# Retention stage: three stack loads of both kinds for six of one, and the output row sums on GpSimd

### Which function is being tuned?

```python
q = jnp.einsum('bld,hde->bhle', query, W_Q)      # 16 heads of 32
k = jnp.einsum('bld,hde->bhle', key, W_K)
v = jnp.einsum('bld,hde->bhle', value, W_V)
q = _xpos(q, downscale=False)
k = _xpos(k, downscale=True)
sim = jnp.einsum('bhnd,bhsd->bhns', q, k) * _decay_mask(L, H)[None]
ret = jnp.einsum('bhns,bhsd->bhnd', sim, v)
mu = ret.mean(axis=-1, keepdims=True)
var = ret.var(axis=-1, keepdims=True)
ret = (ret - mu) / jnp.sqrt(var + GN_EPS)
ret = ret.transpose(0, 2, 1, 3).reshape(B, L, D)
gate = jax.nn.silu(query @ g_w.T + g_b)
return ret * gate @ out_w.T + out_b
```

### What does the change do?

`qkT_hi` and `qkT_lo` become slots 0, 2 and 1, 3 of one tile, in the order q high, q low, k high, k low. A stack block is then filled by three loads of 256 KB, one for each group of 32 partitions and of both kinds: (q high, k high), (q high, k low), (q low, k high). For block 0 the first of them waits for the high parts alone and the other two for the low parts. `out_sum` moves from VectorE (slots 0 and 2, after the causal mask) to GpSimd (slots 0 and 2, first in the slot).

```diff
--- before.py
+++ after.py
@@ -698,8 +698,8 @@
         xT_hi = sb("xT_hi", [P, C, T], F32R)
         xT_lo = sb("xT_lo", [P, C, T], F32R)
         k_rot = sb("k_rot", [P, TT, D])
-        qkT_hi = sb("qkT_hi", [P, 2, C, T], F32R)
-        qkT_lo = sb("qkT_lo", [P, 2, C, T], F32R)
+        qkT = sb("qkT", [P, 4, C, T], F32R)
+        qkT_hi, qkT_lo = qkT[:, 0::2], qkT[:, 1::2]
 
 
 
@@ -757,7 +757,7 @@
         K_SLOTS, Q_SLOTS, V_SLOTS, U_SLOTS, GATE_SLOTS = (0, 2), (3, 5), (6, 8), (12, 13), (10, 14)
 
         X_SLOT, TURN_SLOTS = 1, (10, 11, 12, 13)
-        STACK = 16 * 6
+        STACK = 16 * 3
 
         def all_steps(eng, step):
 
@@ -786,14 +786,15 @@
             def load_stack(hj, par, r, later=True):
 
                 n = 2 * hj + par
-                if r == 0:
-                    sp.wait_ge(s_qklo, 4 * n + 4)
                 if later or r >= 2:
                     sp.wait_ge(s_sc, 16 * n + C * (r - 1))
-                for kind, parts in enumerate(((qkT_hi, qkT_hi, qkT_lo), (qkT_hi, qkT_lo, qkT_hi))):
-                    for k, part in enumerate(parts):
-                        sp.dma_start(stack[S * k:S * (k + 1), kind, r % 2].bitcast(F32),
-                                     part[S * r:S * (r + 1), kind].bitcast(F32)).then_inc(s_stack[r], 16)
+                for k, parts in enumerate((qkT[:, 0::2], qkT[:, 0::3], qkT[:, 1:3])):
+                    if r == 0 and k == 0:
+                        sp.wait_ge(s_qkhi, 4 * n + 4)
+                    if r == 0 and k == 1:
+                        sp.wait_ge(s_qklo, 4 * n + 4)
+                    sp.dma_start(stack[S * k:S * (k + 1), :, r % 2].bitcast(F32),
+                                 parts[S * r:S * (r + 1)].bitcast(F32)).then_inc(s_stack[r], 16)
 
             sp.sem_inc(s_store, 16)
             load_ct(0, 0)
@@ -859,6 +860,12 @@
                 pool.tensor_tensor(heads(k_rot[:, t]), heads(k_rot[:, t]), dtab[:, 1, t].unsqueeze(2).broadcast_to([P, HEADS, S]),
                                    ALU.mult).then_inc(s_kdec, 1)
 
+            def out_sum(hj, par, k):
+
+                pool.wait_ge(s_rows, 8 * (2 * hj + par) + 7 + k)
+                cs = slice(2 * k, 2 * k + 2)
+                pool.tensor_tensor(ret[:, par, cs], ret[:, par, cs], low[:, cs], ALU.add).then_inc(s_ret, 1)
+
             def gated(hj, par, k):
                 m = 2 * hj + par
                 pool.wait_ge(s_rsq, 2 * m + k + 1)
@@ -895,6 +902,8 @@
             def step(hj, par, prev, here, proj):
                 i = 2 * hj + par
                 for s in range(HEADS):
+                    if prev and s in (0, 2):
+                        out_sum(*before(hj, par), s // 2)
                     if proj and s - 2 in K_SLOTS:
                         decay_k(*after(hj, par), K_SLOTS.index(s - 2))
                     if prev:
@@ -1073,12 +1082,6 @@
                 dve.wait_ge(s_shi, g + 1)
                 dve.tensor_tensor(sT_lo[:, k], SB[k][:, 0:3 * P], sT_hi[:, k].bitcast(F32), ALU.subtract).then_inc(s_slo, 1)
 
-            def out_sum(hj, par, k):
-
-                dve.wait_ge(s_rows, 8 * (2 * hj + par) + 7 + k)
-                cs = slice(2 * k, 2 * k + 2)
-                dve.tensor_tensor(ret[:, par, cs], ret[:, par, cs], low[:, cs], ALU.add).then_inc(s_ret, 1)
-
             def widen_rstd(hj, par):
                 dve.wait_ge(s_root, 2 * hj + par + 1)
                 dve.tensor_copy(rstd.rearrange("p t (h s) -> p t h s", h=HEADS),
@@ -1128,8 +1131,6 @@
                         turned_lo(*after(hj, par), TURN_SLOTS.index(s - 1))
                     if here:
                         causal_scores(16 * i + s, s % 2)
-                    if prev and s == 0:
-                        out_sum(*before(hj, par), 0)
 
                     def between():
                         sim_lo(16 * i + s, s % 2)
@@ -1148,8 +1149,6 @@
                             rotate(*n, 2 + Q_SLOTS.index(s - 1), prev, between)
                     if prev:
                         b = before(hj, par)
-                        if s == 2:
-                            out_sum(*b, 1)
                         if s == 7:
                             widen_rstd(*b)
                         if s == 4 and not proj:
```

### Where does the old version spend its time?

One profiled execution on the slowest core, in us unless ns is written; L12 is line 12 of the kernel. 1 busy time (PEld: TensorE's weight loads), 2 busy tenths in 40 slices (PEclk: granted clock), 3 DMA queues, 4 the chain that ended last, 5 costly groups with the idle time before them and its releaser, 6 DMA issues. The chain is left out here.

```text
span 4339.7 us, 84545 instructions
## 1 busy us (share of the span) xinstructions
PE 4008.5 (92%) x26560; PEld 3524.1 (81%) x26560; DVE 3021.6 (70%) x7042; ACT 2708.5 (62%) x7408; POOL 2111.5 (49%) x2271
## 2 busy tenths in 40 slices
PE   5999999999999996999999999999959999999998
PEld 4888888888888875888888888888848888888887
DVE  5888888888888886677777777777744444444444
ACT  4777777777777763555555555555536666666665
POOL 5555655555555642444445444444434444444443
PEclk9999999999999998999999999999969999999999
DMA  3443334433344433344354444444420111111110
GB/s 106 100 102 87 87 89 105 106 91 87 87 100 107 98 82 114 100 126 113 102 134 106 103 131 104 111 124 104 119 90 33 36 41 44 36 36 36 41 44 32
DMA packets 156248, 379.23 MB, mean 87 GB/s; under 512 B 32212, under 2 KB 36948, under 8 KB 154388
## 3 DMA queue, kind: packets, MB, share of 16 engines
q1 hardware_dynamic: 156196, 378.58, 33.2%
HBM read 126.80 MB, written 50.86 MB: 41 GB/s over the span
## 5 line engine op out<-in xcount | busy, mean ns | idle before, releaser
L1634 DVE TENSOR_TENSOR e_diff<-e_recon_bank,e_xT 128x512 f32<-128x512 f32 x512 | 331.5, 687 | 594.8 <-PE e_recon_bank L47 586.3
L1586 ACT ACTIVATE e_diff<-e_diff,e_dcol 128x256 f32<-128x256 f32 x1024 | 508.5, 498 | 222.1 <-DVE e_diff L1634 222.1
L956 ACT ACTIVATE r_sT_hi<-r_scores 128x384 fp32r<-128x384 f32 x512 | 251.8, 492 | 528.4 <-DVE r_scores L1065 526.7
L373 ACT ACTIVATE a_prob<-a_scores,a_nmax 128x256 f32<-128x256 f32 x512 | 241.5, 472 | 289.6 <-DVE a_nmax L435 289.3
L442 DVE TENSOR_SCALAR a_prob<-a_prob,a_rden 128x256 f32<-128x256 f32 (+1 forms) x1024 | 393.7, 426 | 18.1
L45 PE MATMUL a_proj<-a_w_hi,a_xt_hi 128*128 128x512 f32 x768 | 322.4, 420 | 74.0 <-DVE a_w_lo L524 32.6
L1074 DVE TENSOR_TENSOR r_sT_lo<-r_scores,r_sT_hi 128x384 fp32r<-128x384 f32 x512 | 281.8, 550 | 144.5 <-ACT r_sT_hi L956 144.4
L307 POOL TENSOR_TENSOR a_rstd<-a_var,a_power 128x16 f32<-128x16 f32 x128 | 373.0, 2914 | 10.0
L1065 DVE TENSOR_TENSOR r_scores<-r_scores,r_mtab 128x256 f32<-128x256 f32 x512 | 218.0, 426 | 214.1 <-PE r_scores L1239 214.0
L1549 POOL TENSOR_TENSOR e_h_hi<-e_h,e_ones 128x256 fp32r<-128x256 f32 x256 | 158.8, 620 | 415.6 <-ACT e_h L1579 415.6
L45 PE MATMUL e_recon_bank<-e_h_hi,e_dec_hi 128*128 128x256 f32 x1024 | 294.5, 288 | 35.5 <-POOL e_h_lo L1551 35.4
(11 more groups left out here) (219 smaller groups left out, 14590.5 us busy)
## 6 DMA issues: line engine op xcount, KB each, us to landing
a_stack<-a_qkT_hi SPq DMA_DIRECT2D x512, 128.0 KB, 2.5
r_stack<-r_qkT_hi SPq DMA_DIRECT2D x512, 128.0 KB, 2.4
r_xbuf<-x SPq DMA_DIRECT2D x65, 512.0 KB, 5.5
a_stack<-a_qkT_lo SPq DMA_DIRECT2D x256, 128.0 KB, 2.5
r_stack<-r_qkT_lo SPq DMA_DIRECT2D x256, 128.0 KB, 2.4
a_xt_raw<-xT SPq DMA_DIRECT2D x33, 512.0 KB, 6.1
r_ct_raw<-ctxT SPq DMA_DIRECT2D x33, 512.0 KB, 4.7
a_xtok<-x SPq DMA_DIRECT2D x32, 512.0 KB, 7.3
```

Source lines behind the costliest of these rows:

```text
L373: act.activation(prob[:, slot, 0:2 * P], SB[slot % 2][:, 0:2 * P], ACT.Exp, bias=nmax[:, slot, 1:2], accum_out=den[:, slot, 1:2])
L956: act.activation(sT_hi[:, k], SB[k][:, 0:3 * P], ACT.Copy).then_inc(s_shi, 1)
L1586: last = act.activation(diff[:, k, c * T:(c + 1) * T], diff[:, k, c * T:(c + 1) * T], ACT.Square, bias=dcol[:, at:at + 1], accum_out=sq[:, ...
L1634: dve.tensor_tensor(diff[:, k], RB[k][:], xT[:, par, 2 * k:2 * k + 2].rearrange("p c t -> p (c t)"), ALU.subtract).then_inc(s_diff, 1)
```

### How long did it take before?

| what | us |
| --- | --- |
| median of three runs | 4343.99 |
| profiled execution: its own time | 4341.45 |
| its span | 4339.7 |
| stretch 2000 to 3000 us (all retention): TensorE busy | 964.56 |
| VectorE busy | 741.93 |
| ScalarE busy | 544.52 |
| GpSimd busy | 477.93 |
| granted TensorE clock, share of full | 0.98 |

### Faster or slower?

The kernel now needs 1.3% less time.

The changed kernel took 4285.69 us (median of four runs, 4284.86 to 4288.0) against 4342.99 us before (median of four runs), a ratio of 0.9868 (95% interval 0.9853 to 0.9883): 57.3 us less. The prediction was 4310 us in a range from 4290 to 4334. The direction was right, and the gain was 1.7 times as large as forecast.

The account below looks back on a forecast made before the run. TensorE was taken to bound the retention stage (964.56 us busy of 1000). Waits of 0.65 + 0.44 = 1.1 us an element, 34 us over 31 elements, gave 4344 - 34 = 4310 us, range 4290 to 4334.

Parts of the forecast that it names:

- the sum itself: Retention stage: 0.65 + 0.44 = 1.1 us saved per element, over 31 elements 34 us, from 4344 to 4310 us.
- the stack block: Head of every element: first score matmul waits 1.23 us for the last of six stack loads; 0.65 us gained.
- The waits, put at 34 us: TensorE's waits for the stack loads and for ScalarE's squares: 0.65 and 0.44 us an element, 34 us over 31.
- the squares: Before the variance matmuls TensorE waits 0.44 us for ScalarE's squares; they come about a microsecond earlier, so it should go.
- The new limit: After the scores, the K projection needs GpSimd's last low context split; it moves only about 0.65 us, the rest becomes waiting.
- the moved sum: Slot two: the sum held VectorE 0.99 us ahead of operations that ScalarE needs before its squares; GpSimd has slack.
- the sum of slot zero: Sum in slot zero, moved from VectorE to GpSimd: waits for nothing TensorE needs, so no gain was counted.
- The last load of the block: Stack block at the head of an element: last load lands about 1.2 us earlier, near 2403.0 in place of 2404.25.
- The reason given: Stack loads: half the DMA issues, and the high/high load starting before the low parts, leaving two 256 KB loads after them.
- The other side: Stack loads twice as large may land 5.5 us after issue, 0.6 us later than now: 4362 us; slower had chance 0.06.

### Why was the prediction right in its waits and wrong in its size?

The main cause of the 57.3 us is that two waits of TensorE in each element of the retention went, and that with one of them its clock stopped falling. An element took 45.25 us before, or 46.8 us when the clock fell to 1.2 GHz, as in 14 of 29; it takes 44.1 us after, and in none of the 29 does the clock fall. The waits are 29 x 1.16 = 33.6 us of it, the falls 14 x 1.55 = 21.7 us.

- The step that failed is the sum itself, 31 elements times the two waits: it counted the waits and took the clock as given. The profile before showed a granted clock of 0.98 in the stretch, and the prediction did not ask what the missing 0.02 was nor whether the change would touch it. It also took every element as 45.5 us, where they took 45.25 or 46.8 us, 46.0 us in the mean. The 0.02 was one stretch of 3.4 us at 1.2 GHz in about every second element, each time after a wait of 0.43 us and 1.93 us of variance matmuls of 16 columns. In every kernel with that wait the clock fell in the loop's elements (before: 14 of 29; new loads with the sums on VectorE: 6; changed kernel with a useless operation on VectorE: 16), and in every kernel without it, it did not (second sum on GpSimd, with five arrangements of loads and first sum: 0 of 29 each). The wait for the stack block, three times as long, brought no fall: with the sums moved and that wait of 1.22 us left in, the clock was 1.00. The length of an element does not decide it alone either: at 44.72 us with the wait the clock fell, at 44.63 and 44.80 us without it, it did not. Adding 21.7 us to the 34 us forecast would have given 4288 us.
- The Trainium skill, "TensorE: Matmul & The Clock Gate", Part 1 (The HAM clock gate), says that TensorE's clock has two levels and that which one is granted hangs on how busy the engine has been lately. The trace agrees: the windows show 1.00 or 0.50, and in the loop's elements half clock comes only after the thin stretch.
- The waits, put at 34 us: the total was right at 33.6 us, in part by luck, as its two terms missed in opposite directions. For the stack block the prediction took 0.65 us an element; measured were 0.53 us (elements of 45.25 against 44.72 us, with the new loads alone, 4314.4 us). It let the K projection start about 0.1 us after GpSimd's low split of the context, and in the traces it starts 0.23 us after it. For the squares it took their idle time, 0.44 us; measured were 0.62 us (45.25 against 44.63 us, with the sums on GpSimd alone, 4304.4 us). Where nothing is waited for, the variance matmuls start while the score matmul ahead of them still runs, 0.06 us after its start and not 0.65 us after it; the idle time leaves that overlap of 0.16 us out.
- The new limit was named rightly: the K projection, next after the first scores, cannot start before GpSimd's last low split of the context. The stack wait of 1.23 us went, and a wait of 0.60 us for that split came.
- That the moved sum matters because it held VectorE, and not for its own readiness, was right. With the sum left on GpSimd and a useless operation put on VectorE in its place, the kernel took 4350.7 us: ScalarE's squares queue behind work that waits for VectorE, and TensorE waited 1.11 us for them. That the sum of slot zero, of the first half of the output, counts for nothing was right too: with it alone back on VectorE the kernel took 4285.9 us.
- The last load of the block was forecast to land 1.2 us earlier; counted from the last low part of q and k it lands 4.30 us after it in place of 5.60 us, 1.3 us earlier. The reason given was half wrong. It named both the early start of the load that reads high parts alone and fewer, wider loads in place of six. With all three wide loads held back behind the low parts, the block landed 5.77 us after the last low part, TensorE waited 1.39 us for it, more than the 1.22 us with six small loads there, and the kernel took 4310.8 us. With six small loads, four of them issued early, it landed 3.90 us after the last low part, and the kernel took 4289.5 us with elements of 44.1 us. So the early start did all of it, and the wider loads did nothing or a little harm.
- The other side, that a load twice as large lands 5.5 us after its issue and the kernel gets slower, did not come true: the last wide load of the block landed 3.65 us after its issue. It is still late enough that the block lands only 0.04 us ahead of the first score matmul.

What stays open: why the new loads alone brought the falls from 14 to 6 with the same wait ahead of the variances. The falls come with a regular beat and not at random: before the change they are 92.2 us apart, twice 136.5 us (two elements, twice three), with the new loads alone 225.3 or 269.6 us (five or six). No run changed that beat by itself, so what sets it is not shown. The eight falls fewer are 12 us of the 29 us that the new loads gained alone, and in the whole change the moved sums would have given them anyway, as alone they left no fall.

### What carries over to other kernels?

When a stretch shows a granted clock below 1.00, look for the short windows at 0.50 in it and for what TensorE did just ahead of each; here a wait of 0.43 us beside small matmuls cost 1.55 us more each time the clock fell, and a change that removed it gained both. The idle time that a profile lists ahead of a matmul is less than what the wait costs where matmuls overlap: 0.44 us listed were 0.62 us of the element. When several loads fill one block, issue first those whose source is ready first; fewer and wider loads are not faster by themselves. Before an operation is moved to another engine, ask what queues behind it on the engine that it leaves: the gain here was that the queue moved up, and not that the sum was ready sooner.

### What did the runs show of the hardware?

- A wait of 0.43 us ahead of 1.93 us of matmuls of 16 columns went before falls of the clock that cost 1.55 us each, in 14 of 29 elements, while a wait of 1.22 us between the wider matmuls of values, scores and projection brought none, and the same thin matmuls without a wait brought none.
- An operation of 128x512 f32 with two SBUF inputs on VectorE, begun 0.18 us after one of GpSimd of 1.29 us, took 1.67 us and ended 0.56 us after it; other operations of that shape took 0.68 us. "SBUF — State Buffer" in the Trainium skill, section "SBUF: two separate sides", says that VectorE and GpSimd share a pair of ports as "an exclusive lock, not a bandwidth split"; the trace agrees roughly, as VectorE's operation ends 0.56 us after GpSimd's, a little under the 0.68 us that it takes undisturbed. The sum itself shows the same before the change: in slot two it ran into this operation of GpSimd and took 0.99 us, ending 0.55 us after it (rows below), while in slot zero it took 0.68 us. The filler met GpSimd's operation nearer its start and so lasted longer than the sum.

```profile
2412.06 1.29 POOL L867 TENSOR_TENSOR r_ret<-r_ret,r_gate 128x512 f32<-128x512 f32 x1
...
2412.91 0.99 DVE L1080 TENSOR_TENSOR r_ret<-r_ret,r_low 128x512 f32<-128x512 f32 x1
```

- Three loads of 256 KB over 32 partitions each, issued together, kept TensorE waiting for 1.39 us, six of 128 KB for 1.22 us: the same bytes, half the issues, and no gain. A load of 256 KB landed 4.4 us after its issue in the median of the stretch, one of 128 KB 2.4 us.
- A matmul that had to wait for GpSimd's low split started 0.23 us after the split's end, in all kernels that had this wait.
